# A graph layer in one pass: edge groups one round earlier, eight rounds with one dense step, a second order of pieces after the dense steps

### What does this kernel compute?

```python
def _layernorm(x, axis=-1, eps=1e-05):
    m = jnp.mean(x, axis=axis, keepdims=True)
    v = jnp.var(x, axis=axis, keepdims=True)
    return (x - m) / jnp.sqrt(v + eps)

def _L0_gnn_ref(node_feature, edge_index, W_l, b_l, W_r, gamma, beta):
    n = node_feature.shape[0]
    residual = node_feature
    h = _layer_norm(node_feature, gamma, beta)
    src, dst = (edge_index[0], edge_index[1])
    summed = jax.ops.segment_sum(h[src], dst, num_segments=n)
    cnt = jax.ops.segment_sum(jnp.ones((src.shape[0],), h.dtype), dst, num_segments=n)
    mean = summed / jnp.maximum(cnt, 1.0)[:, None]
    out = mean @ W_l.T + b_l + h @ W_r.T
    out = jax.nn.relu(out)
    return out + residual
x = _layernorm(x + _L0_gnn_ref(x, edge_index, ...), axis=-1)
```

### What does the change do?

The stages of a group come one round earlier: load at w + 3, gather at w + 4, selection at w + 5, total at w + 6, scatter at w + 7. The margin by which destinations may run off the even spread falls from 320 to 200 nodes; the step that a group needs is worked out from it. Eight rounds (6, 18, 31, 43, 56, 68, 81, 93) hold one dense step in place of two, so that no group needs a later step than its round has behind it; the dense steps now take rounds 0 to 101, and the scatters into the list skip those eight rounds and start at round -1. From round 103 on (`TAIL`) VectorE, ScalarE and TensorE take the pieces of the groups in another order, and the destination columns are transposed into a bank of pT instead of pA. LAST goes from 111 to 110. The diff, with renamed variables left out:

```diff
@@ -37,8 +37,9 @@
...
 FAR = 1 << 20
-MARGIN = 320
+MARGIN = 200
 FIRST = -3
+INDEX, GATHER, SELECT, TOTAL, OUT = 3, 4, 5, 6, 7
@@ -81,8 +82,6 @@
...
     QB = C // P
-    ROUNDS = NG // 2
-    LAST = max(ROUNDS + 2, NW + 9)
     QUOTA = 6
@@ -98,12 +97,37 @@
...
     def ready_step(w):
-        return min(2 * w + 8, NG - 1)
+        rows = PER_BLOCK * blocks_for(w) + MARGIN
+        return rows // GROUP if rows < N - GROUP else NG - 1
+
+    def first_steps():
+
+        firsts, singles = [], []
+        while not firsts or firsts[-1] < NG:
+            q = len(firsts)
+            firsts.append(2 * q - len(singles))
+            later = [w for w in range(max(q - GATHER, 0), NW) if ready_step(w) < NG - 1]
+            if q > GATHER and later and all(ready_step(w) + 2 <= 2 * (w + GATHER) - len(singles) - 1 for w in later):
+                singles.append(q)
+        return firsts, singles
+
+    FIRSTS, SINGLES = first_steps()
+    ROUNDS = len(FIRSTS) - 1
+    TAIL = ROUNDS + 1
+    LAST = max(ROUNDS + 2, NW + OUT + 1)
+
+    def first_step(q):
+        return FIRSTS[q] if 0 <= q <= ROUNDS else 2 * q if q < 0 else FIRSTS[ROUNDS] + 2 * (q - ROUNDS)
+
+    GROUP_ROUNDS = [q for q in range(-1, 2 * SCATTERS) if q not in SINGLES][:SCATTERS]
+
+    def groups_for(w):
+        return min(-(-blocks_for(w) // QUOTA), SCATTERS) if w >= 0 else 0
     for w in range(NW):
-        assert blocks_for(w) <= QUOTA * (w + 3)
+        assert GROUP_ROUNDS[groups_for(w) - 1] < w + INDEX - 1
         assert PER_BLOCK * blocks_for(w) + MARGIN < GROUP * (ready_step(w) + 1) or ready_step(w) == NG - 1
-        assert PER_BLOCK * blocks_for(w) + MARGIN < N - GROUP or ready_step(w) == NG - 1
+    assert first_step(TAIL) >= NG + 2
@@ -245,11 +269,18 @@
...
+        NO_STEP = Step(-NG, NG)
+
         def steps_of(q):
-            return [Step(2 * q + h, NG) for h in range(2)]
+            first = Step(first_step(q), NG)
+            return first, NO_STEP if q in SINGLES else first.plus(1)
...
             return Step(q - lag, NW)
+
+        def columns_bank(w):
+
+            return (PU if w.at + GATHER < TAIL else PT[0])[:, 0:LANES]
@@ -339,9 +370,8 @@
...
             def a_load(w):
-                for one in range(3) if w.at == 0 else (w.at + 2,):
-                    if one < SCATTERS:
-                        sp.wait_ge(b_sc[one % BODY], 16 * QUOTA * (one // BODY + 1))
+                for one in range(groups_for(w.at - 1), groups_for(w.at)):
+                    sp.wait_ge(b_sc[one % BODY], 16 * QUOTA * (one // BODY + 1))
                 if w.plus(-3).exists():
@@ -354,8 +384,8 @@
...
                 for h, s in enumerate(steps_of(q)):
-                    if h == 0 and window_of(q, 4).exists():
-                        a_load(window_of(q, 4))
+                    if h == 0 and window_of(q, INDEX).exists():
+                        a_load(window_of(q, INDEX))
                     if s.plus(-1).exists():
@@ -422,16 +452,15 @@
...
             pool.memset(S2[:, :], 0.0).then_inc(s_pool0, 1)
-            def scatter(q):
-                if not 0 <= q < SCATTERS:
-                    return
-                u = q % BODY
-                if q >= BODY:
-                    pool.wait_ge(b_sc[u], 16 * QUOTA * (q // BODY))
-                if q == 0:
+            def scatter(g):
+                u = g % BODY
+                if g >= BODY:
+                    pool.wait_ge(b_sc[u], 16 * QUOTA * (g // BODY))
+                if g == 0:
+                    pool.wait_ge(s_pool0, 2)
                     pool.wait_ge(s_rec, 2)
-                pool.tensor_copy(STG[:, u, :, :], REC[:, QUOTA * q:QUOTA * (q + 1), :]).then_inc(b_stage, 1)
-                pool.wait_ge(b_stage, q + 1)
+                pool.tensor_copy(STG[:, u, :, :], REC[:, QUOTA * g:QUOTA * (g + 1), :]).then_inc(b_stage, 1)
+                pool.wait_ge(b_stage, g + 1)
                 for j in range(QUOTA):
@@ -474,13 +503,14 @@
...
                     copied_stats(first)
-                if window_of(q, 5).exists():
-                    gather_window(window_of(q, 5))
+                if window_of(q, GATHER).exists():
+                    gather_window(window_of(q, GATHER))
                 if second.exists():
                     copied_stats(second)
-                scatter(q)
-                if window_of(q, 8).exists():
-                    scatter_out(window_of(q, 8))
+                if q in GROUP_ROUNDS:
+                    scatter(GROUP_ROUNDS.index(q))
+                if window_of(q, OUT).exists():
+                    scatter_out(window_of(q, OUT))
@@ -714,7 +744,7 @@
...
                 dve.wait_ge(a_D, w.times(1, 1))
-                v.tensor_scalar(SEL[:, :], PU[:, 0:LANES], DCF[:, w.slot(2):w.slot(2) + 1], None,
+                v.tensor_scalar(SEL[:, :], columns_bank(w), DCF[:, w.slot(2):w.slot(2) + 1], None,
                                 ALU.is_equal).then_inc(a_sel, 1)
@@ -767,52 +797,73 @@
...
             def one_round(q):
-                w5, w6, w7, w8 = (window_of(q, lag) for lag in (5, 6, 7, 8))
+                gathered, selecting, totalled, ending = (window_of(q, lag) for lag in (GATHER, SELECT, TOTAL, OUT))
...
+                if q >= TAIL:
+                    if ending.exists():
+                        scale_of(ya, ending, a_ysd, a_yrs, a_ynm)
+                    sources_scaled()
+                    if selecting.exists():
+                        same_dst(selecting)
+                    total()
+                    if selecting.exists():
+                        minus_difference(selecting)
+                        counted(selecting)
+                    rectified_window()
+                    counts_inverted()
+                    if totalled.exists():
+                        window_y_stats(totalled)
+                        window_y_aggr(totalled)
+                    low_parts_of_window()
+                    if gathered.exists():
+                        source_stats(gathered)
+                        indices(gathered)
+                        source_aggr(gathered)
+                    return
                 first, second = steps_of(q)
@@ -1005,36 +1056,43 @@
...
             def one_round(q):
-                w5, w6, w8 = (window_of(q, lag) for lag in (5, 6, 8))
+                gathered, selecting, ending = (window_of(q, lag) for lag in (GATHER, SELECT, OUT))
...
                 first, second = steps_of(q)
+                if q >= TAIL:
+                    root_of_window()
+                    root_of_sources()
+                    step_b(first, nothing, sources, nothing, out_of_window, nothing)
+                    wide_dst()
+                    high_part()
+                    return
                 step_b(first, root_of_sources, nothing, sources, root_of_window, out_of_window)
@@ -1180,22 +1238,27 @@
...
             def dst_columns(w):
-                if w.plus(-1).exists():
+                if w.at + GATHER >= TAIL:
+                    pe.wait_ge(b_lo, NG)
+                    pe.wait_ge(a_sel, w.times(1, 0))
+                elif w.plus(-1).exists():
                     pe.wait_ge(a_lo, w.plus(-1).times(1, 1))
                 pe.wait_ge(a_wide, w.times(1, 1))
-                m_.transpose(PU[:, 0:LANES], DB[:, :], ident[:, :]).then_inc(a_D, 1)
+                m_.transpose(columns_bank(w), DB[:, :], ident[:, :]).then_inc(a_D, 1)
             def one_round(q):
-                w5, w6 = window_of(q, 5), window_of(q, 6)
+                gathered, selecting = window_of(q, GATHER), window_of(q, SELECT)
                 first, second = steps_of(q)
                 step_b(first)
-                if w6.exists():
-                    summed_differences(w6)
+                if selecting.exists():
+                    summed_differences(selecting)
                 step_b(second)
-                if w6.exists():
-                    window_product(w6)
-                if w5.exists():
-                    dst_columns(w5)
+                if q >= TAIL and gathered.exists():
+                    dst_columns(gathered)
+                if selecting.exists():
+                    window_product(selecting)
+                if q < TAIL and gathered.exists():
+                    dst_columns(gathered)
...
                 for q in range(FIRST, LAST):
```

More of the change, by code:

```diff
@@ L769, in one_round @@
             def one_round(q):
-                w5, w6, w7, w8 = (window_of(q, lag) for lag in (5, 6, 7, 8))
+                gathered, selecting, totalled, ending = (window_of(q, lag) for lag in (GATHER, SELECT, TOTAL, OUT))
                 def sources_scaled():
-                    if w6.exists():
-                        scale_of(gs, w6, a_sd, a_rs, a_nm)
-                        source_bias(w6)
+                    if selecting.exists():
+                        scale_of(gs, selecting, a_sd, a_rs, a_nm)
+                        source_bias(selecting)
@@ L777, in selected @@
                 def selected():
-                    if w8.exists():
```

(55 more changed lines are left out.)

### What does the profiler show before the change?

One profiled execution on the slowest core, in us unless ns is written; L12 is line 12 of the kernel. 1 busy time (PEld: TensorE's weight loads), 2 busy tenths in 40 slices (PEclk: granted clock), 3 DMA queues, 4 the chain that ended last, 5 costly groups with the idle time before them and its releaser, 6 DMA issues.

```text
span 1794.5 us, 32808 instructions
## 1 busy us (share of the span) xinstructions
PE 1709.5 (95%) x8524; PEld 1407.6 (78%) x8524; DVE 1663.4 (93%) x4729; ACT 1291.6 (72%) x2195; POOL 1077.2 (60%) x1209
## 2 busy tenths in 40 slices
PE   4799999999999999999999999999999999999864
PEld 3588888888888888888888888888888888888753
DVE  3789999999999999999999999999999999999965
ACT  1487777777777777777777777777877877877732
POOL 0367676776676776766766766766766742222342
PEclk9799999999999999999999999999999999999977
DMA  4289888788888888888888888887788887777641
GB/s 144 64 257 279 244 251 247 239 258 251 235 256 255 234 258 251 233 263 245 240 264 246 237 263 240 244 259 245 243 254 243 249 255 247 248 247 240 209 125 58
DMA packets 151084, 418.00 MB, mean 233 GB/s; under 512 B 48227, under 2 KB 48852, under 8 KB 150894
## 3 DMA queue, kind: packets, MB, share of 16 engines
q1 hardware_dynamic: 102126, 312.24, 55.7%
q0 software_dynamic: 48768, 103.63, 20.8%
HBM read 186.59 MB, written 233.42 MB: 234 GB/s over the span
## 4 chain that ended last, share of the span: by engine, by line
PE 81%; DVE 11%; issue 4%; ACT 2%; DMA 1%; SPq 0%; DVEq 0%; POOLq 0%; ACTq 0%
PE pR L1088 9%; PE pR L1089 9%; PE pR L1092 9%; PE pT L1144 9%; PE pL L1088 8%; PE pL L1089 8%; PE pL L1092 8%; PE pA L1172 6%; PE pA L1088 4%; PE pA L1089 4%; PE pA L1092 4%; DVE z_T_lo L637 2%; DVE y_rows L622 1%; DVE xst_bn L633 1%; DVE z_src L738 1%
## 5 line engine op out<-in xcount | busy, mean ns | idle before, releaser
L436 POOL DMA_INDIRECT dense_edges<-rec_stage x504 | 606.3, 1203 | 206.8 <-issue 106.8
L938 ACT ACTIVATE z_rows<-x_rows,xst_rs_nm 128x511 f32<-128x511 f32 x392 | 296.5, 804 | 172.2 <-DVE xst_rs_nm L604 172.2
L1088 PE MATMUL pL<-ws_hi,z_T_hi 128*128 128x512 f32 x784 | 318.5, 406 | 0.0
L1088 PE MATMUL pR<-ws_hi,z_T_hi 128*128 128x512 f32 x784 | 317.9, 405 | 0.0
L1089 PE MATMUL pL<-ws_lo,z_T_hi 128*128 128x512 f32 x784 | 310.2, 396 | 0.0
L1089 PE MATMUL pR<-ws_lo,z_T_hi 128*128 128x512 f32 x784 | 309.2, 394 | 0.0
L938 ACT ACTIVATE out_rows<-y_rows,yst_rs_nm 128x512 f32<-128x512 f32 x392 | 296.8, 807 | 0.0
L628 DVE BATCH_NORM_STATS2 yst_bn<-y_rows 128x6 f32<-128x512 f32 x392 | 270.2, 689 | 6.8
L633 DVE BATCH_NORM_STATS2 xst_bn<-x_rows 128x6 f32<-128x512 f32 x392 | 263.8, 673 | 0.0
L637 DVE TENSOR_TENSOR z_T_lo<-pT,z_T_hi 128x1024 fp32r<-128x1024 f32 x196 | 237.2, 1210 | 6.1 <-ACT z_T_hi L954 6.1
L448 POOL DMA_INDIRECT dst_rows<-in_x,edge_idx x102 | 102.7, 1006 | 222.4 <-DVE ya_rows L758 213.0
(11 more groups left out here) (137 smaller groups left out, 3179.3 us busy)
## 6 DMA issues: line engine op xcount, KB each, us to landing
pass_b_sums<-sums SPq DMA_DIRECT2D x196, 514.0 KB
x_rows<-in_x SPq DMA_DIRECT2D x196, 512.0 KB
result<-out_rows SPq DMA_DIRECT2D x196, 512.0 KB, 5.8
dense_edges<-rec_stage POOLq DMA_INDIRECT x504
edge_idx<-dense_edges SPq DMA_DIRECT2D x102, 1.5 KB, 5.4
src_rows<-in_x,edge_idx POOLq DMA_INDIRECT x102, 6.1
dst_rows<-in_x,edge_idx POOLq DMA_INDIRECT x102, 4.0
dst_sums<-pass_b_sums,edge_idx POOLq DMA_INDIRECT x102, 4.2
```

What stands on the lines that cost most here:

```text
L436: pool.indirect_dma_start(out=dense[:, :], out_offset=bass.IndirectOffsetOnAxis(ap=STG[:, u, j, 3:4], axis=0), in_=STG[:, u, j, 0:3], in_o ...
L938: return a.activation(to, rows, ACT.Identity, bias=st[4][:, slot, t:t + 1], scale=st[3][:, slot, t:t + 1])
L1088: m_.matmul(bank, chunk(hi, k), w_hi[:, k, :], start=start and k == 0, stop=False)
```

### How fast was the old version?

| | before |
|---|---|
| median of 3 runs | 1794.72 us (1793.41 to 1796.9) |
| profiled execution, its own time | 1796.26 us |
| span in the profile | 1794.5 us |
| PE busy | 1709.5 us (95%) |
| DVE busy | 1663.4 us (93%) |
| ACT busy | 1291.6 us (72%) |
| POOL busy | 1077.2 us (60%) |
| mean granted TensorE clock | 0.981 |

### Faster or slower?

Change in run time: -0.97%.

| | before | after |
|---|---|---|
| median | 1795.36 us | 1777.76 us (1776.16 to 1779.86) |
| ratio to before | | 0.9903 (95% interval 0.9886 to 0.9920) |
| profiled span | 1794.5 us | 1774.4 us |
| last dense product ends | 1690.8 us | 1719.5 us |
| from there to the end | 103.7 us | 54.9 us |

Both medians are over four executions. The kernel became faster by 17.6 us. The dense steps end 28.7 us later and what follows them is 48.8 us shorter.

A forecast was written before the change was run, and what follows sets the result against it. TensorE was taken to bound the dense steps, VectorE close behind, and a chain the groups after them. 1794.7 + 33 (dense steps later) - 46 (shorter stretch behind) = 1782 us, taken as 1781, range 1769 to 1791.

The forecast's parts named there:

- a chain's pace: Behind the dense steps no engine is full; ten edge groups follow one another at 8.8 us each.
- 15 us to the differences of group 98: Behind the dense steps: group 98 must fetch sums stored by the last step; its difference comes 15 us after the last dense product.
- three intervals of 7.8 us: Behind the dense steps, after group 98: three more groups at about 7.8 us each with the new order and bank.
- 20 us of drain: At the kernel's end: 20 us in the 58 us forecast behind the dense steps.
- VectorE's work under the matmuls: Behind the dense steps: the new order and bank let part of VectorE's work run under the matmuls, about 7.8 us a group.
- 33 us among the dense steps: Dense steps end 33 us later: eight single rounds at 12 us, less 12.9 us and 50.4 us for rounds dropped.
- 46 us behind them: Behind the dense steps: five groups stay, taking 58 us instead of 103.7, entered as 46 us less.
- 12.0 forecast: Rounds with one dense step: estimated at 12 us each, eight of them.
- the wait for the high part: In a single round: TensorE's wait between sum and product is no longer covered, on top of 10.3 us of TensorE.
- VectorE's need of 11.0 us: In a single round: VectorE needs about 11.0 us, 5.7 for a group and 5.3 for a step.
- one round without a group: Among the dense rounds: one fewer round without a group, taking 12.9 us off.
- the full rounds, three fewer: Among the dense rounds: three fewer full rounds at 16.8 us each, taking 50.4 us off.

### Why was the forecast right, and where its account was not?

The forecast was a gain from 1794.7 to 1781 us; the measured time is 1777.8 us. It said that the edge groups left over when the dense steps are done run at a chain's pace with no engine full, that five of ten would move in among the dense steps, and that a new order would quicken those that stay.

**Main cause.** The gain of 17.6 us comes mainly from the new order of pieces behind the dense steps. There VectorE now forms the next group's source statistics and scales while TensorE multiplies, and the interval between two groups falls from 8.28 to 6.66 us at the full clock, which TensorE keeps for most of them. Taken apart by runs on the chip: the new order, with the destination columns in their own bank and nothing moved, took 0.9918 of the time before (a gain of 14.4 us); stages one round closer alone took 0.9960 (7.7 us); both together, without single rounds, 0.9900 (17.7 us); with the single rounds (rounds with one dense step instead of two) as well, the change as it is, 0.9903 (17.6 us). So behind the new order the closer stages, which move one group, bring another 3 us (the intervals of 0.9918 and 0.9900 overlap). The eight single rounds, which move four more groups, add nothing: they make the dense steps end later by what they save behind them. In all, the dense steps end 28.7 us later, and the time behind them falls from 103.7 to 54.9 us.

**The pace behind the dense steps.** The forecast took 8.8 us a group before, which the trace confirms (8.81). For after it put together 15 us to the differences of group 98, three intervals of 7.8 us and 20 us of drain. Measured were 13.6 us, intervals of 8.2, 6.6 and 6.7 us (7.2 on average), and 19.8 us. So the 7.8 us were too much; that the mean of all four intervals is 7.8 us too is luck, as it takes in one of 9.7 us ahead of group 98. With ten or nine groups in a row the new order gives 7.3 and 7.1 us, since most intervals take 6.65 to 6.67 us. The reason given, VectorE's work under the matmuls, is what the chain shows: at full clock an interval was 8.28 us, through the source statistics and scales of the next group, and is 6.66 us, through product and total.

The other part is TensorE's clock, for which the forecast had no term. Before, it was 0.76 on average over this stretch, and the five intervals in which it was mostly at the lower level (1.2 GHz) took 9.0 to 9.6 us; after, it was 1.00 from 1740 to 1760 us. Those five took 45.8 us together, where five at the full clock would take 41.4 us, so a full clock alone would have given the old order 4.4 of the 14.4 us. But the new order needs the clock as well, since the product is now on the chain: the interval from 1734.0 to 1742.2 us, most of whose product ran at the lower level, took 8.2 us, and the one ahead of group 98, at a mean clock of 0.65, took 9.7 us, no less than the 9.0 to 9.6 us of the old order. With the old bank, the execution whose clock fell most took 1791.4 us and kept hardly any of the gain. So the new order is quicker at the full clock, but not where the mean clock is 0.65. The Trainium skill, page "TensorE: Matmul & The Clock Gate", section "HAM oscillation — how this bites in real kernels", tells of a matmul kernel whose bursts lie between waits for DMA and which loses the full clock again and again. The trace agrees for the old order, though its waits are for VectorE and ScalarE: the clock was 0.69 to 0.83 in every 20 us from 1700 to 1780 us. How the new order keeps it up, with idle time of 1.7 and 0.7 us in each interval, no run here shows.

**The moved groups: the step of the account that failed.** Five groups moved were to cost 33 us among the dense steps and to save most of 46 us behind them. Both sums came out near (28.7 and 48.8 us), but they were never split by part, and so hid that the single rounds break even. A single round took 12.2 us (12.0 forecast; the first 11.3), the eight together 96.5 us. With the new order, the single rounds made the stretch of rounds with groups 28.4 us longer (1579.8 against 1551.4 us) and the one behind the dense steps 28.6 us shorter (54.9 against 83.5 us): 7.1 us a group either way, and no gain, 0.9903 against 0.9900. With the old order they cost the same (28.6 us), but a group behind the dense steps is dearer: that stretch became 34.3 us shorter (60.6 against 94.9 us), 8.6 us a group. There the single rounds pay: closer stages and single rounds took 0.9927, closer stages alone 0.9960. The two parts compete for the same idle time, and their gains don't add up. The Trainium skill, page "Perfetto Trace Analysis", section "Optimization Strategy", says that regimes limited by different engines may gain when they are interleaved. The closer stages agree (0.9960), and so do the single rounds with the old order; the single rounds with the new order do not.

**What a single round costs.** The forecast named the wait for the high part, laid bare between sum and product, and VectorE's need of 11.0 us. The wait was for the total of the group before, 1.6 us of TensorE, as VectorE reached it only behind all of the dense step's work. With the total moved forward the wait was 0.8 us and the round 11.65 us, yet the kernel took 1778.3 us, no less: the full rounds right behind it went from 16.7 to 16.84 us. VectorE, busy 11.17 of 11.7 us in a single round, is the likely limit. So the second half of the forecast's reason fits, and the wait was not what set the kernel's time.

**Smaller terms.** Group 98, which needs sums of the last dense step, had its differences 13.6 us after the last dense product (15 forecast). But the chain leads there through the product of group 97, which ran at half the clock (5.5 us, 1726.47 to 1731.96), and its total, so the stored sums did not set it. The 28.7 us by which the dense steps end later are 96.47 us for the single rounds, less 13.76 us for one round without a group (12.9 forecast), less 52.85 us for the full rounds, three fewer and each a little shorter (50.4 forecast), less 1.16 us of a start that was earlier in this execution.

**The bank of the destination columns.** Without single rounds, and with the old bank and TensorE's old order put back, the kernel took 1776.4 to 1791.4 us, by how TensorE's clock fell. In two intervals with the same course of the clock the old bank took 8.46 us and the new one 8.20 us. So the bank's own part is 0.26 us an interval (an estimated 6.9 us with the old bank at the full clock, 6.66 with the new one, 8.28 in the old order), and most of the shorter chain is VectorE's and ScalarE's order. Open: whether the new bank also helps to keep the clock up.

### What carries over to other kernels?

When two parts of a change work on the same idle stretch, price each as it is with the other in place: moving work out of a stretch is worth what a piece costs there after the stretch has been improved. In a chain between engines, look for what an engine does on the chain that depends on nothing late, and do it while another engine's long piece runs. And where two engines are both nearly full, a wait that is taken away on one shows up again elsewhere; count the work of the second engine before moving pieces about.

### What did the runs show of the hardware?

The granted clock of TensorE in a stretch with pauses was not a fixed property of the kernel: the kernel without single rounds and with the old bank had mean clocks of 0.978 to 0.991 in five executions and spans of 1789.6 to 1774.6 us, 15 us apart, where the kernel before stayed between 1790.6 and 1794.9 us on the same chip. That is most of the change's whole gain. A group's product took 3.05 us at the full clock (from 1744.13 us in the changed kernel) and 5.5 us at the lower level (from 1726.47 us). In the slowest of the five the clock was 0.71 over the 99 us behind the dense steps, where the product lies on the chain; of the others only span and clock are known, so that the difference arises there is likely, not shown.
